# Mamba mixer with mixture of experts: one more state's product of y moved to ScalarE, its sum made by TensorE, and W1's low parts in two spells

## What was changed

In each half chunk two states, 0 and 8, are now started by ScalarE: `y_t` has a second tile, state 8's product goes into it (`first_y(..., 1)`, at units 10 and 26), and VectorE adds states 1 to 7 and 9 to 15 into the first. `turn_back` runs one pass more for every block: both tiles go through TensorE in its transpose mode and are summed in PSUM. Many pieces of the neighbouring chunks' work are put at other units on GpSimd, TensorE, ScalarE and VectorE. At the start of the expert stage GpSimd makes the low parts of W1's first block, waits until the first tokens are split, and then makes the other three blocks, row tile by row tile; VectorE's split of W2 waits piece by piece instead of for all of them.

```diff
+BEGIN = (0, 8)
-        y_t = sb("y_t", [P, 2, TS, HT * P])
+        y_t = sb("y_t", [P, 2, len(BEGIN), TS, HT * P])
+        def begun(g):
+            return g // STATES * len(BEGIN) + sum(n <= g % STATES for n in BEGIN)
         def added(g):
-            return g - g // STATES
+            return g + 1 - begun(g)
         def wait_y(eng, g, ts):
             if g < 0:
                 return
-            if g % STATES == 0:
-                eng.wait_ge(y_begun, g // STATES * TS + ts + 1)
+            if g % STATES in BEGIN:
+                eng.wait_ge(y_begun, (begun(g) - 1) * TS + ts + 1)
             else:
                 eng.wait_ge(y_added, (added(g) - 1) * TS + ts + 1)
...
# TensorE, turn_back
                 pe.wait_ge(y_added, added(c * UNITS + STATES * (half + 1) - 1) * TS)
+                pe.wait_ge(y_begun, (2 * c + half + 1) * len(BEGIN) * TS)
                 for tile in range(2):
                     for ts in range(TS):
-                        mm = pe.matmul(dst[:, tile * T + ts * P:tile * T + ts * P + P],
-                                       y_t[:, half, ts, (2 * pair + tile) * P:(2 * pair + tile + 1) * P], ident[:, :],
-                                       start=False, stop=tile == 1 and ts == TS - 1)
+                        for i in range(len(BEGIN)):
+                            mm = pe.matmul(dst[:, tile * T + ts * P:tile * T + ts * P + P],
+                                           y_t[:, half, i, ts, (2 * pair + tile) * P:(2 * pair + tile + 1) * P],
+                                           ident[:, :], start=False,
+                                           stop=tile == 1 and ts == TS - 1 and i == len(BEGIN) - 1,
+                                           is_transpose=True)
...
# ScalarE
-            def first_y(k, half):
-                if half == 0:
+            def first_y(k, half, i):
+                if half == 0 and i == 0:
                     act.wait_ge(*was_read(k, TURN_C))
-                if k:
+                if k and i == 0:
                     act.wait_ge(ring_mm, made(k - 1, TB3 if half else TB1))
-                g = k * UNITS + STATES * half
+                n = BEGIN[i]
+                g = k * UNITS + STATES * half + n
                 for ts in range(TS):
                     act.wait_ge(h_turned, g * TS + ts + 1)
-                    act.activation(y_t[:, half, ts, :], h_tok[:, ts, :], ACT.Copy,
-                                   scale=c_tok[:, k % 2, ts, 0:1]).then_inc(y_begun, 1)
+                    act.activation(y_t[:, half, i, ts, :], h_tok[:, ts, :], ACT.Copy,
+                                   scale=c_tok[:, k % 2, ts, n:n + 1]).then_inc(y_begun, 1)
...
# ScalarE's list, some of the moves
+                    elif unit == 10:
+                        if scans:
+                            first_y(k, 0, 1)
...
+                    elif unit == 26:
+                        if scans:
+                            first_y(k, 1, 1)
...
+                    elif unit == 29:
+                        if prepare and not first_of_image(k + 1):
+                            first_exps(k + 1, 0)
...
                     elif unit == 31:
-                        if prepare and not first_of_image(k + 1):
-                            first_exps(k + 1, 0)
                         if prepare:
                             soft(k + 1, 1)
...
# VectorE
-                    wait_y(dve, g - 1, ts)
-                    acc = y_t[:, half, ts, :]
+                    wait_y(dve, g - 1 if n == 1 or n - 1 not in BEGIN else g - 2, ts)
+                    acc = y_t[:, half, 0, ts, :]
...
-                        if unit >= LAG and (unit - LAG) % STATES:
+                        if unit >= LAG and (unit - LAG) % STATES not in BEGIN:
                             add_y(k, unit - LAG)
...
# experts, GpSimd
-            for block_ in range(KT):
-                for kt in range(KT):
-                    cols = slice(block_ * TF, block_ * TF + TF)
-                    pool.wait_ge(w1_high, block_ * KT + kt + 1)
-                    pool.tensor_tensor(w1_lo[:, kt, cols], w1_raw[:, kt, cols], w1_hi[:, kt, cols],
-                                       ALU.subtract).then_inc(w1_split, 1)
+            for kt in range(KT):
+                low_w1(0, kt)
+            pool.wait_ge(tok_split, KT)
+            for kt in range(KT):
+                for block_ in range(1, KT):
+                    low_w1(block_, kt)
...
# experts, TensorE
-                    pe.wait_ge(w1_split, f + KT)
+                    pe.wait_ge(w1_split, KT if f == 0 else KT * (KT - 1) + 1 + f // KT)
...
# experts, VectorE
                 dve.wait_ge(raw_in[f % RS], (f // RS + 1) * 16)
+                dve.wait_ge(w1_split, KT + (KT - 1) * (f // KT + 1))
...
-            dve.wait_ge(w1_split, FT)
             split_w2(0)
```

More of the change, by code:

```diff
@@ L379, in _ @@
                 inject(0, unit)
[L380 removed]
+                if unit == 4:
+                    keep_tail(1)
                     make_du(0, 1)
[L382 removed]
+                elif unit == 9:
                     add_tap(1, 0, 0)
+                elif unit == 10:
+                    add_tap(1, 0, 1)
                 elif unit == 11:
[L385 to L386 removed]
                     add_tap(1, 0, 2)
[L388 removed]
                     add_tap(1, 1, 0)
@@ L416, in _ @@
                         inject(k, unit)
-                    if unit == 1:
+                    if unit == 3:
                         if scans and not first_of_image(k):
                             first_decay(k, 1)
-                    elif unit == 6:
+                    elif unit == 4:
+                        if prepare:
+                            keep_tail(k + 1)
                         if scans:
                             make_du(k, 1)
-                    elif unit == 8:
+                    elif unit == 9:
                         if prepare:
                             add_tap(k + 1, 0, 0)
+                    elif unit == 10:
+                        if late:
+                            sum_tokens(k - 2)
+                        if prepare:
+                            add_tap(k + 1, 0, 1)
                     elif unit == 11:
                         if prepare:
-                            add_tap(k + 1, 0, 1)
-                    elif unit == 12:
-                        if prepare:
                             add_tap(k + 1, 0, 2)
-                    elif unit == 13:
-                        if prepare:
                             add_tap(k + 1, 1, 0)
@@ L440, in _ @@
                             make_carry(k, 1)
+                    elif unit == 16:
                         if prepare:
                             add_tap(k + 1, 1, 2)
-                    elif unit == 18:
-                        if prepare:
                             add_tap(k + 1, 2, 0)
-                        if late:
-                            sum_tokens(k - 2)
                     elif unit == 19:
@@ L658, in _ @@
                     x_proj(1, 0)
+                elif unit == 21:
                     x_proj(1, 1)
@@ L711, in _ @@
                     elif unit == 6:
+                        if finish:
+                            out_tile(k - 1, 0, 0)
+                            out_tile(k - 1, 0, 1)
                         if prepare:
                             in_tile(k + 1, 3, 1)
-                        if finish:
-                            out_tile(k - 1, 0, 0)
                     elif unit == 7:
                         if finish:
-                            out_tile(k - 1, 0, 1)
                             out_tile(k - 1, 0, 2)
@@ L721, in _ @@
                             out_tile(k - 1, 1, 0)
+                            out_tile(k - 1, 1, 1)
                     elif unit == 8:
[L723 to L726, removed]
                         if finish:
@@ L743, in _ @@
                             out_tile(k - 1, 2, 0)
+                    elif unit == 12:
+                        if finish:
                             out_tile(k - 1, 2, 1)
-                    elif unit == 12:
+                            out_tile(k - 1, 2, 2)
+                    elif unit == 13:
                         if prepare:
@@ L748, in _ @@
                             in_tile(k + 1, 7, 1)
-                    elif unit == 13:
                         if finish:
-                            out_tile(k - 1, 2, 2)
                             out_tile(k - 1, 2, 3)
+                    elif unit == 14:
+                        if finish:
                             out_tile(k - 1, 3, 0)
-                    elif unit == 14:
+                    elif unit == 15:
                         if finish:
@@ L757, in _ @@
                             out_tile(k - 1, 3, 2)
-                    elif unit == 15:
-                        if finish:
                             out_tile(k - 1, 3, 3)
+                    elif unit == 16:
                         if prepare:
                             in_tile(k + 1, 8, 0)
```

(98 more changed lines are left out.)

74 lines of the change are left out of this document (34 added, 40 removed).

## The computation

```python
def step(h, inp):                       # selective scan, per token
    u_t, d_t, b_t, c_t = inp
    dA = jnp.exp(d_t[..., None] * A)
    dBu = (d_t * u_t)[..., None] * b_t[:, None, :]
    h = dA * h + dBu
    y = jnp.einsum('bdn,bn->bd', h, c_t)
    return (h, y)
...
y = ys.transpose(1, 0, 2) + u * D_skip
y = y * jax.nn.silu(z)
out = y @ out_proj_w.T
...
h = jax.nn.gelu(jnp.einsum('bsd,edf->ebsf', x, W1) + b1[:, None, None, :], approximate=False)
out_e = jnp.einsum('ebsf,efd->ebsd', h, W2) + b2[:, None, None, :]
return jnp.einsum('be,ebsd->bsd', expert_weights, out_e)
```

## The kernel as it stood

| | |
|---|---|
| time, median of three | 5303.12 us (5300.42 to 5303.28) |
| profiled execution | 5301.86 us, span 5300.1 us |
| TensorE busy | 4696.6 us (89%) |
| VectorE busy | 4105.3 us (77%) |
| ScalarE busy | 3424.4 us (65%) |
| GpSimd busy | 3392.9 us (64%) |
| mixer's last store issued | at 3871.28 us |
| first product of the experts' hidden layer | at 3897.13 us |

### One profiled run, no edit

One profiled execution on the slowest core, in us unless ns is written; L12 is line 12 of the kernel. 1 busy time (PEld: TensorE's weight loads), 2 busy tenths in 40 slices (PEclk: granted clock), 3 DMA queues, 4 the chain that ended last, 5 costly groups with the idle time before them and its releaser, 6 DMA issues. The chain is left out here.

```text
span 5300.1 us, 72259 instructions
## 1 busy us (share of the span) xinstructions
PE 4696.6 (89%) x24243; PEld 3862.7 (73%) x24243; DVE 4105.3 (77%) x4002; ACT 3424.4 (65%) x6963; POOL 3392.9 (64%) x3845
## 2 busy tenths in 40 slices
PE   7888888888888888888888888888689999999999
PEld 5777767676777777676767776767568888888887
DVE  5999999999999999999999999999942221212121
ACT  7887888888878888888788888887522222222222
POOL 6988998999889888998899899988610000000000
PEclk8999999999999999999999999999789999999999
DMA  2111111111111111111111111111221010101010
GB/s 94 49 53 51 62 57 53 53 56 53 53 51 60 59 53 52 56 52 53 52 57 61 54 51 54 55 53 49 74 76 48 24 48 24 48 25 48 24 48 16
DMA packets 139305, 272.40 MB, mean 51 GB/s; under 512 B 12561, under 2 KB 46225, under 8 KB 138546
## 3 DMA queue, kind: packets, MB, share of 16 engines
q1 hardware_dynamic: 138936, 267.77, 15.7%
HBM read 216.86 MB, written 50.86 MB: 51 GB/s over the span
## 5 line engine op out<-in xcount | busy, mean ns | idle before, releaser
L355 POOL TENSOR_TENSOR dbh<-du,b_rep 128x1020 f32<-128x1020 f32 x1024 | 2411.7, 2355 | 121.2 <-PE h_tok L537 111.9
L1192 DVE TENSOR_TENSOR_SCAN dbh<-da,dbh 128x1024 f32<-128x1024 f32 x1024 | 2324.2, 2272 | 6.2 <-ACT da L954 6.2
L954 ACT ACTIVATE da<-delta,neg_a 128x255 f32<-128x255 f32 x4096 | 1700.4, 463 | 580.2 <-DVE dbh L1192 579.0
L537 PE MATMUL h_tok<-ident,dbh 128*128 128x128 f32 x8192 | 1201.1, 286 | 475.1 <-DVE y_t L1203 404.4
L537 PEld LDWEIGHTS h_tok<-ident,dbh 128*128 128x128 f32 x8192 | 939.1, 145 | 784.3 <-DVE dbh L1192 608.0
L1203 DVE SCALAR_TENSOR_TENSOR y_t<-h_tok,c_tok,y_t 128x512 f32<-128x512 f32 x1920 | 1323.2, 727 | 10.3 <-PE h_tok L537 8.8
L500 PE MATMUL ring<-xn,w_big 128*128 128x256 f32 x4096 | 1051.0, 397 | 31.4 <-ACT zs L902 26.8
L1556 DVE SCALAR_TENSOR_TENSOR g_lo<-g,wf,g_hi 128x512 fp32r<-128x512 f32 x256 | 192.3, 751 | 1070.2 <-ACT g_hi L1518 1070.2
L500 PEld LDWEIGHTS ring<-xn,w_big 128*128 128x128 f32 x4096 | 770.6, 199 | 152.2 <-ACT zs L902 34.3
L1514 ACT ACTIVATE g<-h_ps,early 128x512 f32<-128x512 f32 x256 | 176.1, 688 | 1014.9 <-PE h_ps L1462 1014.9
L319 POOL TENSOR_TENSOR cv<-cv,taps 128x512 f32<-128x512 f32 x384 | 489.1, 1274 | 41.5 <-ACT taps L884 26.5
(11 more groups left out here) (119 smaller groups left out, 4696.3 us busy)
## 6 DMA issues: line engine op xcount, KB each, us to landing
b_rep<-b_scr SPq DMA_DIRECT2D x512, 256.0 KB, 3.2
x_t<-in_x SPq DMA_DIRECT2D x32, 512.0 KB, 4.6
x<-in_x SPq DMA_DIRECT2D x32, 512.0 KB, 4.6
x_scr<-x SPq DMA_DIRECT2D x32, 512.0 KB, 4.3
tn_scr<-d SPq DMA_DIRECT2D x32, 512.0 KB, 3.7
tn<-tn_scr SPq DMA_DIRECT2D x32, 512.0 KB, 6.4
x2t<-x_scr SPq DMA_DIRECT2D x32, 512.0 KB, 5.4
out<-x2t SPq DMA_DIRECT2D x16, 1024.0 KB, 5.1
```

Source lines behind the costliest of these rows:

```text
L355: pool.tensor_tensor(slot[:, :, 1:T], du[:, half, :, 1:T], rep, ALU.mult)
L537: mm = pe.transpose(h_tok[:, ts, d * P:d * P + P], dbh[:, unit % HS, d, ts * P:ts * P + P], ident[:, :])
L954: last = act.activation(da[:, unit % DS, d, 1:T], delta[:, k % 2, HT * half + d, 1:T], ACT.Exp, scale=neg_a[:, HT * half + d, n:n + 1])
L1192: dve.tensor_tensor_scan(h, da[:, unit % DS].rearrange("p a t -> p (a t)"), h, 0.0, ALU.mult, ALU.add).then_inc(h_ready, 1)
```

## Forecast, written ahead of the run

VectorE was taken to pace the mixer. From 5303 us, 83 us of removed product pairs and 5 us at the turn to the experts came off, and 10 us for new stalls went on: 5225 us, range 5208 to 5248.

## Measured

The edit saved 1.3% of the run time.

| | before | after |
|---|---|---|
| time, median | 5303.2 us | 5232.86 us (5231.34 to 5234.36) |
| ratio to before | | 0.9869, 95% interval 0.9853 to 0.9884 |
| span of the profiled execution | 5300.1 us | 5231.5 us |
| first to last scan of the mixer | 3765.5 us | 3703.6 us |
| last scan to first hidden product of the experts | 63.8 us | 56.4 us |

The change makes the kernel about 70 us faster. Of the 68.6 us between the two spans, 61.9 us lie between the mixer's first and last scan, 7.4 us in the turn to the experts, 0.3 us ahead of the first scan, and 1.0 us is given back in the expert stage.

A forecast was written before the change was run, and what follows sets the result against it.

The forecast's parts named there:

- The work removed: Mixer, VectorE: one product pair fewer per half chunk, 64 x 1.30 = 83 us off the pacing engine.
- That ScalarE's and TensorE's part costs nothing by itself: Mixer: ScalarE's 128 products, 2.7 us a chunk against some 17 us waiting, and TensorE's short products in idle time cost nothing.
- The charge of 10 us for new waits: Mixer: about 10 us of new stalls, from ScalarE's late product at units 10 and 26 and GpSimd's bunched taps.
- scans starved by GpSimd: Mixer: GpSimd, with 2.6 us less slack a chunk, feeds the scans with taps bunched; part of the 10 us charge.
- That GpSimd's wait for the first exponentials goes: Mixer: GpSimd's 7 us wait per chunk for the first decays' exponentials should mostly go, as they come two units earlier.
- TensorE's second pass: Mixer, turn_back: 16 more short TensorE products per chunk, about 0.15 us each, into idle time.
- The turn to the experts: Between mixer and experts: held-back low parts free the token split; TensorE's small products then gate the start; 5 us saved.

## Afterwards

### Why the prediction was right in its sum and wrong in the place of the waits

**The work removed: right, and the main cause.** The forecast took 64 pairs of products off VectorE, which paces the mixer, at 1.30 us each, 83 us. Measured, 64 pairs at 1.304 us, 83.5 us, are gone from its timeline, and the mixer's scans span 61.9 us less (3703.6 against 3765.5 us). With the product given back to VectorE and the rest of the change kept, the kernel took 5326.9 us, 94 us more than the changed kernel's 5232.9 and 23 us more than the kernel before. The whole gain in the mixer hangs on that product.

**That ScalarE's and TensorE's part costs nothing by itself: wrong for ScalarE without the moves in the lists.** With the product alone moved and the lists of before, the kernel took 5289.7 us: 59.6 us of the 83.5 were lost at one place, unit 10. ScalarE's product pushed back its take of the convolution's input by 2.0 us, TensorE's next projection waited for the PSUM bank which that take frees, and the turning of h stood behind that projection; VectorE waited 1.95 us a chunk. With two places mended, that take and three of the taps' multiplications at other units on ScalarE and one projection tile later on TensorE, the time was 5236.5 us. All the other moves in the mixer together bring nothing: with all of them, but W1's part as before, it was 5238.7 us. They took away 8.1 us of short waits at unit 26 and brought 16 us at unit 31. A mean slack (some 17 us a chunk on ScalarE) said nothing of this, since the wait arises in a queue's order.

**The charge of 10 us for new waits: right in kind, too small, and in the wrong place.** The forecast placed them at units 10 and 26, behind ScalarE's late product, and at scans starved by GpSimd. Measured, VectorE's idle time in the mixer grew by 19.6 us, from 11.0 to 30.6 us, with 0.9 us of it at units 10 and 26 and none behind GpSimd. The two units are where the moved product, with the lists of before, had lost 59.6 and 7.3 us, so the forecast named the right places for lists that the change had already mended. 16.1 us lie at unit 31, where VectorE waits for TensorE to turn the state. There the granted clock is 0.50, the lower of its two levels: eight projection products take 3.78 us in a chunk that waits and 1.99 us in the next, which doesn't. The Trainium skill, page "TensorE: Matmul & The Clock Gate", Part 1, says that the gate knows just these two rates; the rows at 0.50 and 1.00 agree. The wait follows the length of the half-clock spell: of chunks 1 to 30, the 16 with a 6.8 us spell all wait, and the 14 with 3.4 us or none don't. It stays, and grows to 23.6 us, with the product back on VectorE, and it is gone where only the two places of the lists are new; so the other moves make it, not the product. Which of them does is not settled: with projection tiles 12 and 13 put back, the kernel took 5237.9 us with 9 long spells, but with the lists of the full change and only W1's part put back their number fell from 16 to 11 as well, so that run doesn't tell. With the eight projection products of that place put behind the turning of h, the wait at unit 31 went, one of 23.5 us came up one turning later, and the time was 5234.2 us.

**That GpSimd's wait for the first exponentials goes: right, and worth nothing.** It was 147.2 us between 1000 and 3700 us before and is no longer among GpSimd's waits. But a kernel that keeps 134 us of it has a mixer 3 us shorter than the full change. VectorE had never waited for GpSimd there.

**TensorE's second pass: mis-sized.** The forecast charged 16 more short products a chunk. The number of TensorE's records is the same, 24243. The code has 16 ordinary f32 products of 128x128 a chunk before, and each stands in the trace as two records (752 in 111.8 us from 1000 to 3800 us); it has 32 in transpose mode after, and each stands as one (784 in 115.1 us, for two tiles). The second pass was paid for by the first one's mode.

**The turn to the experts: right, 5 us forecast.** From the last scan to the first hidden product it took 7.4 us less. With W1's low parts in one spell again this stretch was 5.0 us longer and the kernel took 5238.7 us, 5.9 us more than with two. The token split's steps went from 1.5 and 1.65 us beside GpSimd to 0.42 and 0.69 us alone, and TensorE's small products then set the start, as forecast. The Trainium skill, page "SBUF — State Buffer", section "Who interferes with whom", says that a VectorE instruction with two SBUF inputs contends with a GpSimd one that reads SBUF; the subtraction at 1.65 us beside 0.69 us agrees. The other 2.4 us were not foreseen and come from TensorE's clock: two groups of eight averaging products behind the last scan took 3.62 and 3.24 us before, at a granted clock of 0.50 and 0.58, and 2.55 and 1.97 us after, at 0.73 and 1.00; why the low clock fell there before and not after is not shown. Nor was the 1.0 us foreseen that the expert stage gave back. The two spells are not its cause, as with W1's part as before the stage took 1404.4 us too. The low clock reached 4.4 us into the stage after and 3.1 us before, which goes the same way; no run tried it.

The sum, 5303 - 83 - 5 + 10 = 5225 us, came out 8 us low: the waits were 19.6 us and not 10 us, steps grew by 2 us, the expert stage gave back 1 us, and the turn gave 2 us more. That it came so near is in part luck, as 2 us of the turn's gain are the clock's and the charge for waits was put at places that stayed nearly free of them.

### What to carry to other kernels

When work moves off the pacing engine, follow what the taker does right after it: here a PSUM bank freed 2 us later, ahead of the wrong instruction in a third engine's queue, would have cost 60 of 83 us. Moves at one place in each of two lists mended that; move only what a wait in the trace asks for, as a relist of everything brought no more and made waits of its own. An engine with 10 to 15% of slack is not safe where its clock can halve (TensorE was 88% busy in chunks 1 to 30): look at its longest half-clock spell beside the slack at that place, not at the mean.

### What the runs showed of the hardware that was not expected

- Transpose mode also adds into PSUM: `turn_back` sums two y tiles onto the product of u and D that way. Two 128x128 f32 tiles in that mode cost TensorE as much as one by an ordinary product with the identity (115.1 us for 784 records against 111.8 us for 752).
- Half-clock spells came in lengths of 3.4 and 6.8 us at the same units in chunk after chunk, and on a busy TensorE. In the changed kernel it was 78 to 86% busy in the 7 us ahead of each of the 22 spells at unit 30 and idled for 0.55 us at most at a stretch; it was 90 to 93% busy ahead of the 14 at that unit in the kernel before, all of them 3.4 us long. Their sum over chunks 1 to 30 hardly moved the time (311 us with the turning first, at 5234 us; 218 us in the changed kernel, at 5233 us). What cost time was a long one with the turning of h behind its products: of the kernels with the mixer's full lists, the one with W1 in two spells waited in 16 of 16 such chunks, the one with W1 in one spell in 11 of 11.
- VectorE's recorded durations grew by 14 ns a scan and 13 ns a product, with a step from start to start that stayed at 3.50 us. A mean duration is not a step.
